# A six-layer local-attention stack on eight cores: GpSimd takes the split of the probabilities, the mixed heads leave PSUM in one pass, and each engine's order of work is new

**Trace summary.** One profiled execution on the slowest core, in us unless ns is written; L12 is line 12 of the kernel. 1 busy time (PEld: TensorE's weight loads), 2 busy tenths in 40 slices (PEclk: granted clock), 3 DMA queues, 4 the chain that ended last, 5 costly groups with the idle time before them and its releaser, 6 DMA issues.

```text
span 470.2 us, 23415 instructions; the slowest of 8 cores (461.9 to 470.2 us)
## 1 busy us (share of the span) xinstructions
PE 423.5 (90%) x8870; PEld 322.5 (69%) x8870; DVE 394.8 (84%) x1418; ACT 376.5 (80%) x1476; POOL 287.7 (61%) x438
## 2 busy tenths in 40 slices
PE   7988999999999979889898988898988989898986
PEld 3775567687777757767676766777776767676654
DVE  5775898988899957899998999998999998999823
ACT  3573577979798947989989898989899998989755
POOL 1355887764677744487775768775878755665200
PEclk9787888888888857999999999999999999999999
DMA  7700222231121210222231212401222310000100
GB/s 184 227 3 1 57 60 68 59 115 40 52 66 58 79 68 20 59 59 59 59 123 42 59 58 61 135 29 43 60 59 75 116 31 26 26 27 24 28 2 19
DMA packets 22863, 28.61 MB, mean 61 GB/s; under 512 B 4192, under 2 KB 20960, under 8 KB 22752
## 3 DMA queue, kind: packets, MB, share of 16 engines
q1 hardware_dynamic: 22464, 26.77, 19.3%
q10 hardware_dynamic: 288, 0.33, 0.2%
HBM read 18.24 MB, written 0.20 MB: 39 GB/s over the span
## 4 chain that ended last, share of the span: by engine, by line
PE 60%; ACT 22%; issue 10%; DVE 7%; POOL 0%; ACTq 0%; DVEq 0%
PE PS L648 10%; PE PS L668 9%; PE PS L417 8%; ACT L912 8%; PE PS L554 6%; PE PS L567 6%; PE PS L597 4%; ACT heads L885 4%; PE PS L699 2%; PE PS L582 2%; PE PS L620 2%; ACT pe L860 2%; ACT sq L835 2%; ACT gate L908 2%; PE PS L584 1%
## 5 line engine op out<-in xcount | busy, mean ns | idle before, releaser
L1239 POOL TENSOR_TENSOR rsum<-rt 128x256 f32<-128x256 f32 (+1 forms) x144 | 100.4, 717 | 65.2 <-DVE rt L1075 42.7
L1227 POOL TENSOR_TENSOR sq_lo<-sq 128x256 bf16<-128x256 f32 (+1 forms) x144 | 91.0, 640 | 56.9 <-ACT sq L835 56.2
L860 ACT ACTIVATE pe<-sh,rn 128x64 f32<-128x64 f32 x288 | 96.7, 336 | 1.8
L885 ACT ACTIVATE heads<-PS 64x128 f32<-64x128 f32 (+1 forms) x288 | 75.3, 262 | 19.3 <-PE PS L648 15.3
L554 PE MATMUL PS<-xs,w_qkv 128*128 128x128 bf16 (+1 forms) x864 | 70.2, 222 | 0.0
L835 ACT ACTIVATE sq<-PS 128x256 f32<-128x256 f32 (+1 forms) x144 | 52.9, 368 | 21.0 <-PE PS L554 18.8
L417 PE MATMUL PS<-filler 128*128 128x512 bf16 x164 | 60.8, 424 | 7.4 <-ACT heads L885 5.9
L648 PEld LDWEIGHTS PS<-pT,v_before 32*128 32x128 bf16 x1584 | 43.9, 94 | 33.7 <-issue 24.6
L648 PE MATMUL PS<-pT,v_before 32*128 32x64 bf16 x1584 | 65.4, 192 | 0.7 <-ACT heads L885 0.6
L648 PE MATMUL PS<-pT,v_own 32*128 32x64 bf16 x1584 | 64.0, 191 | 0.0
L1064 DVE STREAM_SHUFFLE partner<-PS 128x256 f32<-128x256 f32 (+1 forms) x144 | 60.8, 422 | 0.0
(11 more groups left out here) (125 smaller groups left out, 940.6 us busy)
## 6 DMA issues: line engine op xcount, KB each, us to landing
w_qkv<-in_w_qkv SPq DMA_DIRECT2D x48, 192.0 KB, 2.9
v_before<-v_own SPq DMA_DIRECT2D x72, 96.0 KB, 2.0
wo<-in_wo SPq DMA_DIRECT2D x6, 512.0 KB, 4.7
w<-in_w SPq DMA_DIRECT2D x6, 384.0 KB, 4.8
v_before<-v_own SPq DMA_DIRECT2D x48, 32.0 KB, 1.9
w<-in_w SPq DMA_DIRECT2D x6, 192.0 KB, 5.7
rot<-in_rot SPq DMA_DIRECT2D x1, 768.0 KB, 6.4
wq_a_sb<-in_wq_a ACTq DMA_DIRECT2D x1, 256.0 KB, 3.6
```

The costliest lines, as they stand in the source:

```text
L860: last = act.activation(pe_[:, n % R3, cols], sh[:, n % R3, cols], ACT.Exp, scale=rn[:, n % R4, 2 * j + h:2 * j + h + 1], accum_out=total[ ...
L885: last = act.activation(dst[:, g:], src[:, g:], ACT.Copy)
L1227: pool.tensor_tensor(pairs_of(sq_lo[:, n % R3, c, :])[:, :, u:], pairs_of(words)[:, :, u:], pairs_of(part(words, HIGH))[:, :, u:], ALU.sub ...
L1239: pool.tensor_tensor(pairs_of(rsum[:, n % R4, c, :])[:, :, u:], turned_by(0), turned_by(1), ALU.add).then_inc(rotsum[c], 1)
```

**Starting point.**

| what | before |
|---|---|
| time, median of 3 runs | 471.37 us (468.68 to 474.31) |
| profiled execution: time, span of the slowest core | 472.13 us, 470.2 us |
| spans of the 8 cores | 461.9 to 470.2 us |
| PE busy | 423.5 us (90%) |
| DVE busy | 394.8 us (84%) |
| ACT busy | 376.5 us (80%) |
| POOL busy | 287.7 us (61%) |
| chain that ended last | PE 60%, ACT 22%, issue 10%, DVE 7% |

**Task.**

```python
x = layernorm(x + cron_root_attention(x))                # first stage, 16 heads
y = x
for i in range(6):                                       # DEPTH, dim 128, 16 heads of 64
    y = attn_layer(shift_tokens(y), Wqkv[i], q_scale[i], k_scale[i], Wo[i]) + y
    y = ffn_layer(shift_tokens(y), g[i], b[i], W1[i], b1[i], W2[i], b2[i]) + y
return layernorm(x + y)

def attn_layer(x, ...):          # windows of 32 tokens, each sees its own and the one before
    q, k, v = split(x @ Wqkv); q, k = l2norm(q) * qs, l2norm(k) * ks; rotary with scale
    attn = softmax(mask(q @ k_two_windows.T * 8)); return (attn @ v_two_windows) @ Wo
```

**Modification.** GpSimd instead of VectorE splits the probabilities (`lower_probs`). The two mixing halves write different columns of banks 5 and 6, so the second half no longer waits for a copy, and `keep_heads` copies both at once, in two instructions of 64x256 in place of four of 64x128. The tile `heads` is laid out by chunk. The semaphores of the halves become `half_mixed`, `mixed` and one `heads_kept`. The loops over the steps of all four engines are written in another order, with some stages at another unit offset, among them the rotary sum of GpSimd (from step + 3 to step + 1) and the keys' normalisation of VectorE (from step + 2 to step + 1). `START_FILL`, the number of matmuls on zeros that TensorE does before the input has landed, goes from 14 to 20.

```diff
...
 CORES = 8
-START_FILL = 14
+START_FILL = 20
 BATCH, SEQ, DIM = 4, 512, 128
...
         keys = sb("keys", [P, PAIRS, WIN + SLOTS])
-        heads = sb("heads", [P, PAIRS, SLOTS])
+        heads = sb("heads", [P, CHUNKS, PAIRS, CHUNK])
...
         v_moved = [sem(f"v_moved_{i}") for i in range(V_RING)]
-        mixed = [sem("mixed_01"), sem("mixed_23")]; heads_kept = [sem("heads_kept_01"), sem("heads_kept_23")]
+        half_mixed = sem("half_mixed"); mixed = sem("mixed"); heads_kept = sem("heads_kept")
...
                     if n:
-                        pe.wait_ge(heads_kept[1], n)
+                        pe.wait_ge(heads_kept, n)
                     keep_clock(B_MIX, 2 if n < FILLED else 1)
                 else:
-                    pe.wait_ge(heads_kept[0], n + 1)
+                    pe.wait_ge(half_mixed, n + 1)
                 words = lambda a: a.bitcast(BF16).rearrange("k (c e) -> k c e", e=2)
...
                                 k = slice(WIN * w, WIN * (w + 1))
-                                last = pe.matmul(PS[:, B_MIX + g, j * 2 * WIN:(j + 1) * 2 * WIN],
+                                out_of = PS[:, B_MIX + g, 0:8 * WIN].rearrange("p (h j a q) -> p h j a q", h=2, j=2, a=2)
+                                last = pe.matmul(out_of[:, :, j, half, :],
                                                  v[side][k, j * P:(j + 1) * P, a], p[k, j, side, b],
                                                  start=(side == 0 and i == 0), stop=(side == 1 and i == 2))
-                last.then_inc(mixed[half], 1)
+                last.then_inc((half_mixed, mixed)[half], 1)
...
                 l, s = m // CHUNKS, m % CHUNKS
-                for kept in heads_kept:
-                    pe.wait_ge(kept, m * QUADS + qd + 1)
+                pe.wait_ge(heads_kept, m * QUADS + qd + 1)
                 if qd == 0:
...
                 for hp in (2 * qd, 2 * qd + 1):
-                    last = pe.matmul(PS[:, bank_f(m), columns(s, F_MIX)], wo[:, l % 2, hp, :], heads[:, hp, rest(s)],
+                    last = pe.matmul(PS[:, bank_f(m), columns(s, F_MIX)], wo[:, l % 2, hp, :], heads[:, s, hp, columns(s)],
                                      start=(hp == 0), stop=(hp == PAIRS - 1))
...
             for step in STEPS:
-                norm_a(step + TICK_0)
+                chunk(step, 3, ln_var)
+                fill(step)
+                fill(step)
                 unit(step, 2, project, 0)
-                chunk(step, 4, up, 1, f_xn, f_gates)
-                fill(step)
-                unit(step, -3, mix, 1)
-                at_last(step, 2, z_variance, 0)
-                chunk(step, 1, out_project, 0)
-                fill(step)
-                unit(step, 0, scores)
+                unit(step, 1, sum_squares)
                 chunk(step, 2, out_project, 3)
                 fill(step)
-                unit(step, 1, spread_norms)
-                unit(step, 1, values)
+                chunk(step, 4, up, 1, f_xn, f_gates)
+                unit(step, 2, project, 1)
+                unit(step, 0, scores)
+                chunk(step, 1, out_project, 0)
+                chunk(step, 2, ln_centre)
+                at_last(step, 1, z_centre, 0)
                 early(step, 4, up, 0, f_gate, f_up)
                 chunk(step, 1, out_project, 1)
-                chunk(step, 2, ln_centre)
+                unit(step, 1, values)
+                at_last(step, 2, z_variance, 0)
                 unit(step, -2, mix, 0)
-                unit(step, 2, sum_squares)
+                unit(step, 1, spread_norms)
                 fill(step)
-                unit(step, 3, project, 1)
-                chunk(step, 2, ln_var)
+                unit(step, -2, mix, 1)
                 chunk(step, 1, out_project, 2)
                 early(step, 4, down)
-                at_last(step, 1, z_centre, 0)
+                norm_a(step + TICK_0)
             keep_clock(B_NORM, 3)
...
-                    act.wait_ge(mixed[1], n - V_RING + 1)
+                    act.wait_ge(mixed, n - V_RING + 1)
                 act.activation(v_own[:, n % V_RING, :], PS[:, B_PROJ, 0:COLS], ACT.Copy).then_inc(v_raw, 1)
-            def keep_heads(n, half):
+            def keep_heads(n):
                 l, s, qd = place(n)
-                act.wait_ge(mixed[half], n + 1)
+                act.wait_ge(mixed, n + 1)
                 if l:
...
                     f = slice(h * HD, (h + 1) * HD)
-                    src = PS[f, B_MIX:B_MIX + 2, 0:4 * WIN].rearrange("p g (j h q) -> p g j h q", j=2, h=2)[:, :, :, h, :]
-                    at = s * CHUNK + 2 * half * WIN
-                    dst = heads[f, 2 * qd:2 * qd + 2, at:at + 2 * WIN].rearrange("p j (g q) -> p g j q", g=2)
-
-                    g = 0 if s + half else 1
-                    last = act.activation(dst[:, g:], src[:, g:], ACT.Copy)
-                last.then_inc(heads_kept[half], 1)
+                    src = PS[f, B_MIX:B_MIX + 2, 0:8 * WIN].rearrange("p g (h c q) -> p c g h q", h=2, q=WIN)[:, :, :, h, :]
+                    dst = heads[f, s, 2 * qd:2 * qd + 2, :].rearrange("p j (a g q) -> p (j a) g q", a=2, g=2)
+                    last = act.activation(dst, src, ACT.Copy)
+                last.then_inc(heads_kept, 1)
...
             for step in STEPS:
+                at_last(step, 2, z_rstds, 0)
+                early(step, 3, table, LN_EXP)
+                next_rotary(step, 4)
+                unit(step, -2, keep_heads)
+                chunk(step, 2, ln_log)
                 norm_a(step + TICK_0)
-                chunk(step, 3, ln_rstd)
-                chunk(step, 5, next_tokens)
-                unit(step, -3, keep_heads, 1)
-                at_last(step, 2, z_rstds, 0)
-                unit(step, -1, exponents)
-                chunk(step, 2, ln_square)
-                unit(step, 1, copy_values)
-                next_rotary(step, 4)
-                unit(step, -2, keep_heads, 0)
+                unit(step, 3, squared, 0)
+                early(step, 3, gates)
+                chunk(step, 2, ln_rstd)
+                chunk(step, 4, next_tokens)
+                unit(step, 2, log_norms)
                 unit(step, 3, squared, 1)
-                chunk(step, 2, ln_log)
-                unit(step, 2, log_norms)
-                unit(step, 3, squared, 0)
+                at_last(step, 1, z_square, 0)
                 unit(step, 2, norms)
-                at_last(step, 1, z_square, 0)
+                unit(step, 0, exponents)
+                unit(step, 2, copy_values)
+                chunk(step, 1, ln_square)
                 early(step, 3, table, GELU)
-                early(step, 3, gates)
-                early(step, 3, table, LN_EXP)
             act.preload_act_table_set(GELU)
...
-            def lower_probs(n):
-                dve.wait_ge(normed, n + 1)
-                words = pn[:, n % R2, :]
-                dve.tensor_tensor(part(words, LOW), words, part(words, HIGH), ALU.subtract).then_inc(probs, 1)
-
             def turn(n):
...
                 if n >= R3:
-                    dve.wait_ge(mixed[1], n - R3 + 1)
+                    dve.wait_ge(mixed, n - R3 + 1)
                 dve.transpose(pT[:, n % R3, :].bitcast(U32), pn[:, n % R2, :].bitcast(U32)).then_inc(turned, 1)
...
             for step in STEPS:
-                norm_a(step + TICK_0)
-                unit(step, 0, find_peaks)
                 early(step, 4, hidden)
+                unit(step, 2, cosines, 1)
+                chunk(step, 3, ln_shift)
+                unit(step, -1, invert_sums)
+                unit(step, 1, normalise_keys)
+                at_last(step, 0, z_add, 0)
+                unit(step, -1, divide)
+                unit(step, 0, shift)
+                at_last(step, 3, z_scale, 0)
+                unit(step, 2, sines, 0)
+                early(step, 4, next_x)
                 unit(step, 2, floor_squares)
-                chunk(step, 3, ln_scale)
-                unit(step, -1, invert_sums)
-                chunk(step, 3, ln_shift)
-                unit(step, 0, shift)
-                unit(step, -1, divide)
-                early(step, 4, next_x)
-                unit(step, 3, swap, 1)
-                unit(step, -1, lower_probs)
+                unit(step, 2, sines, 1)
                 unit(step, 3, cosines, 0)
-                unit(step, 2, lower_norms)
+                chunk(step, 1, residual)
                 unit(step, 3, swap, 0)
                 unit(step, -1, turn)
-                unit(step, 3, cosines, 1)
-                chunk(step, 1, residual)
-                unit(step, 2, normalise_keys)
-                unit(step, 3, sines, 1)
-                unit(step, 3, sines, 0)
-                at_last(step, 0, z_add, 0)
-                at_last(step, 3, z_scale, 0)
+                chunk(step, 2, ln_scale)
+                unit(step, 1, find_peaks)
+                unit(step, 2, lower_norms)
+                norm_a(step + TICK_0)
+                unit(step, 3, swap, 1)
```

(18 more changed lines are left out.)

**Predicted.** It took VectorE as the bound before (TensorE at the lower clock) and TensorE after; 15 us won at full clock and 4 us at the lower clock gave 471 - 19 = 452 us, likeliest 451, range 438 to 466 us.

**After the run.** New time over old: 1.399, so slower.

| | before | after |
|---|---|---|
| time, median | 470.02 us (467.26 to 474.31, 4 runs) | 653.98 us (652.75 to 657.98, 4 runs) |
| ratio, 95% interval | | 1.399 (1.388 to 1.410) |
| profiled execution: time, span of the slowest core | 472.13, 470.2 us | 657.98, 656.2 us |
| mean granted clock of that core | 0.916 | 0.704 |

Slower by 40%. The ratio compares only runs in which no die was held back by a lower clock than the other, so it is not exactly the quotient of the two medians (1.391).

The account below looks back on a forecast made before the run.

Parts of the forecast that it names:

- VectorE bounds the kernel before, TensorE in the low-clock stretch: Kernel before: VectorE busy 121.0 of 130 us at full clock; at granted clock 0.81 TensorE leads, 130.6 of 140 us.
- ScalarE comes to 4.7 us per unit: ScalarE's head copies: four of 270 ns become two of 383 ns, 0.3 us less per unit, 4.7 in all.
- The mixing halves free TensorE of a wait: TensorE's mixing: same matmuls in 5.0 us per unit, with no more waiting between the two halves.
- waits that go: TensorE at the lower clock: 22 units each win 0.2 us from vanished waits, 4 us.
- VectorE falls to about 4.65 us per unit: VectorE: losing one 554 ns instruction per unit takes it from some 5.2 us to about 4.65 us.
- TensorE becomes the bound, 5.3 us per unit, 452 us in all: Changed kernel: TensorE busy 93% of the time, a unit 5.3 us instead of 5.6, 471 - 19 = 452 us.
- The strongest way to slower, the split waiting in GpSimd's queue: GpSimd's queued split delays transpose and mixing, or keys: 0.15 us more per unit, 482 us; slower by over 1%: 0.07.

**Why the prediction was wrong.**

The main cause of the slowdown is two misplaced lines of ScalarE. The change's new order puts the written load of the table set with Ln and Exp ahead of the GELU gates and the load of GELU's set behind them, where before GELU's stood ahead and the common set's behind. From the first gates on, the compiler's own loads then bring Ln and Exp from two different sets, twice per unit in 63 of 72 units: 213 table loads in the program in place of 35, at 1283 ns each in the trace. That is 228 us more on an engine that had been busy 80% of the span. With the two lines put back the changed kernel took 487.5 us in place of 654.0; with only these two lines misplaced, the kernel of before took 723.9 us (one run) in place of 472.4.

The Trainium skill says on its page "ScalarE: Activation LUTs", section "Table sets: the hidden batching unit", that exp behind ln costs one load, because `natural_log_exp_and_others` has both. Before the first gates, with that set loaded by hand, the trace agrees: there is no load between Ln and Exp at 89 us. Behind them it doesn't, with one load ahead of each: here the saving held only while the common set was the one loaded, and the loads that the compiler placed didn't bring it back. The section "What ACT_TABLE_LOAD costs" gives about 1283 ns and a drain, 2.66 us in all; the trace has 1283 ns, with the instruction before ended within 0.03 us of the load's start and the next one begun within about 0.02 us of its end, and the 232.7 us of ScalarE's busy time that went with 178 loads are 1.31 us each. The measurement decides: 1.3 us.

Step by step:

- **VectorE bounds the kernel before, TensorE in the low-clock stretch.** The second half fits, the first is not borne out. VectorE was the busiest engine at full clock, but the chain of work that ended last ran through it for 6% of the stretch from 200 to 330 us, through TensorE for 48% and through ScalarE for 34%. Being busiest is not being waited for. No run took work off VectorE without handing it to another engine, so what that alone is worth stays open; taking 18 us off ScalarE alone changed the time by nothing.
- **ScalarE comes to 4.7 us per unit.** This is the step that failed. The sum counted only the copies (four of 270 ns for two of 383; measured 376, so that term was right to 2%) and left out the loads, whose lines stood in the diff. Measured: 60 units in the 500 us from 100 to 600 us, 8.3 us each, with ScalarE busy 97% of it.
- **The mixing halves free TensorE of a wait.** It does, but the wait was next to nothing: in the kernel before TensorE's mixing matmuls stood idle 0.6 us for copies of the heads in the whole run, where the sum had 4 us from waits that go in the low-clock stretch alone. With both halves in their own columns and nothing else changed, the kernel took 470.7 against 471.4 us.
- **VectorE falls to about 4.65 us per unit.** This failed too, and was hidden under the loads. With the tables in place VectorE was busy 397.5 us, not 394.8 - 40 = 355. Its sine product, the one with both operands in SBUF, grew from 412 to 665 ns in the mean, 144 times 253 ns or 36 us. In busy time, where overlapping instructions count once, it grew from 54.0 to 95.8 us, as much as the split had freed (40.1 us). The groups, first of the kernel before, then of the changed one with the tables in place:

```profile
L1075 DVE TENSOR_TENSOR rt<-partner,rot 128x256 f32<-128x256 f32 (+1 forms) x144 | 54.0, 412 | 0.0
```

```profile
L1071 DVE TENSOR_TENSOR rt<-partner,rot 128x256 f32<-128x256 f32 (+1 forms) x144 | 95.8, 665 | 0.0
...
L1071 DVE TENSOR_TENSOR rt<-PS,rot 128x256 f32<-128x256 f32 (+1 forms) x144 | 56.2, 390 | 6.9 <-ACT sq L835 6.9
```

The cosine product beside it reads one operand from PSUM and hardly changed (377 ns before, 390 here). The timeline of that kernel shows one such product beside GpSimd's split:

```profile
253.90 0.61 POOL L1255 TENSOR_TENSOR pn<-pn 128x256 bf16<-128x256 f32 x1 [0.63 <-DVE pn L1121]
254.07 0.66 DVE L1071 TENSOR_TENSOR rt<-partner,rot 128x192 f32<-128x192 f32 x1
...
254.72 0.34 DVE L1071 TENSOR_TENSOR rt<-partner,rot 128x192 f32<-128x192 f32 x1
```

The first of two products of one shape starts while GpSimd works and takes 0.66 us, ending 0.22 us after GpSimd; the second, which starts with GpSimd idle, takes 0.34. It is so for all 144: the 113 that started with a GpSimd instruction under way, and at least 0.1 us of it to go, took 741 ns in the mean, the other 31, which started first or beside an idle GpSimd, 389 ns. In the kernel before only 10 started behind one (752 ns); with the split moved alone in the old order none did, and the product kept 393 ns. The Trainium skill, page "SBUF — State Buffer", section "Who interferes with whom", says that VectorE and GpSimd share a pair of ports under an exclusive lock; these rows agree. Moving work between the two is then no plain transfer. The order and the split both bring them together: with the order changed and the split still on VectorE 44 started behind GpSimd's work, with the split on GpSimd as well 113. That this contention alone cost the gain is not shown: with the split on GpSimd left out the product still took 574 ns and the kernel 483 us, at the same ratio to before (1.030) as with the split.

- **TensorE becomes the bound, 5.3 us per unit, 452 us in all.** The sum itself had a slip: 5.0 us of work at 93% busy is 5.4 us per unit, which wins 0.2 us in each of 50 units and gives 457 us, not 452. And the bound did not come. With the tables in place a unit took 5.8 us (60 in 350 us) and the kernel 487.5. No engine was full: in that kernel, of 130 us, these were busy:

```profile
core 7: us, PE busy (x) PEld busy (x) DVE busy (x) ACT busy (x) POOL busy (x), PEclk, DMA share, GB/s
...
200.00:330.00 130.00, 116.04 (x2596) 94.84 (x2595) 115.21 (x392) 100.87 (x394) 99.42 (x153) 0.89 0.21 62
```

and these were among the longest waits (100 to 460 us):

```profile
ACT heads L882 <- PE PS L649: 45.0, 51, 2.1
...
DVE rn_lo L1089 <- ACT rn L848: 22.9, 15, 2.5
...
PE PS L567 <- DVE partner L1060: 20.9, 24, 1.6
```

TensorE's value projection waits for VectorE to empty the projection bank, and VectorE waits for ScalarE's norm. All 15 of the latter waits end some 1.9 us after a wanted table load began: the new order puts the gates and their two loads ahead of the norms in a step, where they stood behind them before, and the same wait was 0.0 us in the kernel before. That makes this move a likely part of the 3%, but it was not run by itself. The new order with the split still on VectorE took 497.9 us, 25.5 over before, and with it on GpSimd 487.5. Which of the reordered stages costs this was not separated, and the lower granted clock (0.89 here, 1.00 before in the same stretch) is mixed into it. The clock is not all of it: the core with the highest mean clock (0.957) took 477.7 us, and the slowest core before, at 0.916, took 470.2.
- **The strongest way to slower, the split waiting in GpSimd's queue.** It is real but belongs to the old order: there the split moved alone took 515.6 us, with 47.5 us of VectorE's transpose waiting for it. In the new order it was not the cause: there the transpose waited 1.5 us for it in the whole run.

**What to carry to other kernels.**

In a diff that reorders an engine's work, first check every instruction that sets state for its neighbours: a table load must stand on the right side of the function it serves, and here two loads misplaced by a few lines cost two more in nearly every unit. Before calling the busiest engine the bound, read how much of the chain that ended last runs through it: here 6%. Count the program's table loads before and after. Work moved from VectorE to GpSimd is worth its time only if the products with two SBUF operands that now run beside it, and the handover back, have room; the same move cost 44 us in one order and saved 10 in another.

**What the runs showed of the hardware that was not expected.**

The granted clock fell with a stalled ScalarE. In the slowest core its mean was 0.916 in the kernel before, with TensorE 90% busy; 0.704 in the changed kernel, with TensorE 81% busy; 0.613 in the old order with only the loads misplaced (79%); and 0.874 in the changed kernel with the loads back (89%). The ranges over the eight cores don't overlap between the kernels with and without misplaced loads: 0.916 to 0.933 and 0.874 to 0.957 against 0.704 to 0.775 and 0.613 to 0.657. The cost of a stalled ScalarE thus came twice: one projection matmul took 222 ns in the mean before, 261 in the changed kernel and 232 with the loads back. But the busy share alone doesn't tell the clock: with the loads back and the split left out TensorE was busy only 86% of the span, and the clock of that core was 0.950.
